# Six buffers of probabilities, pair 0's sine and relu on ScalarE, and a new order of steps, in a decoder layer

### Which function is being tuned?

```python
# x: (32, 56, 128), ctx: (32, 1500, 128); 16 heads of 8
q_proj, k_proj = elu1(q @ proj), elu1(k @ proj)          # linear attention, 32 features
x = layernorm(x + (q_proj @ (k_proj.T @ v)) / (q_proj @ k_proj.sum()) @ w_out + b_out)

qh, kh, vh = x @ Wq.T + bq, ctx @ Wk.T + bk, ctx @ Wv.T + bv
attn = softmax(qh @ kh.T / sqrt(8))                       # (16 heads, 56, 1500) a sequence
x = layernorm(x + (attn @ vh) @ Wo.T + bo)

hidden = x @ W1 + b1                                      # 512 wide
imag = w_imag * sin(theta + hidden * 0.1)
phase = cos(theta) * w_real + sin(theta) * w_imag
x = layernorm(x + relu(hidden + phase * imag * 0.1) @ W2 + b2)
```

### What was edited?

PBUF goes from 4 to 6; the probabilities, which lay in the 4,096 columns of the early features, get a tensor of 6 x 896 columns that the early features share. Pair 0's sine was a polynomial on VectorE, in sixteen instructions, and its relu four instructions of VectorE; both are now done by ScalarE as those of pair 1 are. The load of the table for the sine is a step of its own, `sine_table`, behind the last exponential. All steps stand in a new order. The diff, with the order cut to its start, its middle and its last part:

```diff
@@ -48,7 +48,7 @@
 VT = S // KP // KC
 KVW = FEAT + 1
 ATW = FEAT + G
-PBUF = 4
+PBUF = 6
 WARM, SPARK = 8, 16
 
 ASIDE_BANKS, RING_BANKS, O_BANK = (0, 2), (4, 5, 6), 7
@@ -86,67 +86,68 @@
 
 
 ORDER = """
-    warm.0 kq.0 kq.1 expand exps.0.0 exps.0.1 values shift.0 elu.0.0 exps.1.0 kfeat.0 qfeat.0 K_high.0.0 elu.0.1 shift.1
-    ones.0 fill.4 mask.0 K_full.0.0 fill.0 weight_halves K_high.0.1 divide.0 kfeat.1 elu.1.0 kv.0 split.1.0 copy_a.0 K.0.0
-    attend.0 K_full.0.1 residual.0 rest.0.0 K.0.1 K_high.0.2 turn_a.0 stats.0 copy_x1.0 qbias.0 K_full.0.2 apply.0 split.1.1
...
-    S.0.8
-    S.0.9 M.2.0 M.2.1 M.2.2 M.2.3 PV.0.6 M.2.4 PV.0.7 PV.0.8 M.2.5
-    S.0.10 V.3.0 fill.5 rowmax.1
-    S.0.11 place.1 PV.0.9 stack.2 V_out.3.0 angles_in placed.1 M.2.6 PV.0.10 PV.0.11 M.2.7
-    S.1.0 qmax.2 M.2.8 O.0 rest.2.2
-    S.1.1 V_out.3.1 V.3.1 V.3.2
-    S.1.2 V_out.3.2 PV.1.0 qmax.3
-    S.1.3 coefficient ones.2 M.2.9 M.2.10
-    S.1.4 PV.1.1 PV.1.2 M.2.11 M.2.12
-    S.1.5 M.2.13 PV.1.3
-    S.1.6 M.2.14 rest.3.0 M.2.15 PV.1.4
-    S.1.7 M.2.16 M.2.17 PV.1.5
-    S.1.8 M.2.18 M.2.19
...
-    S.2.7 M.3.14 M.3.15 PV.2.3 M.3.16
-    S.2.8 residual_y.0 Y.0 PV.2.4 stats.2 M.3.17 M.3.18 M.3.19
-    S.2.9 PV.2.5 diag.3 PV.2.6 M.3.20
-    S.2.10 PV.2.7 rowmax.3
-    S.2.11 PV.2.8 apply.2 placed.3 place.3 PV.2.9 PV.2.10
-    S.3.0
-    S.3.1 PV.2.11
-    S.3.2 turn_x2.0 O.2 PV.3.0 PV.3.1 copy_x2.0 turns.0 sine.0
-    S.3.3
-    S.3.4 O.3 hidden.0 ones.3
-    S.3.5 z.0 normalise.1 PV.3.2
-    S.3.6 PV.3.3
-    S.3.7 PV.3.4 relu.0
+    stack.0 expand warm.0 shift.0 kq.0 kq.1 values weight_halves elu.0.0 exps.0.0 elu.0.1 kfeat.0 qfeat.0 mask.0 exps.0.1
+    fill.0 fill.3 kfeat.1 shift.1 copies exps.1.0 elu.1.0 divide.0 kv.0 K_high.0.0 split.1.0 K_full.0.0 K.0.0 residual.0
+    attend.0 rest.0.0 K.0.1 turn_a.0 qbias.0 out.0 stats.0 copy_a.0 apply.0 split.1.1 ones.0 V.0.0 K.0.2 K_high.0.1 kv.1
...
+    S.0.7 M.1.17 PV.0.3 M.1.18 M.1.19 K.3.2 M.1.20 PV.0.4 M.2.0 PV.0.5 rowmax.1 M.2.1 M.2.2 K_high.3.2 K_full.3.2
+    S.0.8 PV.0.6
+    S.0.9 M.2.3 M.2.4 PV.0.7
+    S.0.10 M.2.5 fill.5 M.2.6 angles_in PV.0.8
+    S.0.11 place.1 PV.0.9 PV.0.10 PV.0.11 placed.1 V.3.0 O.0 V_out.3.0 rest.3.0 M.2.7 coefficient
+    S.1.0
+    S.1.1 V_out.3.1 V.3.1 V_out.3.2
+    S.1.2 V.3.2
+    S.1.3 M.2.8 M.2.9 PV.1.0 PV.1.1 M.2.10 M.2.11
+    S.1.4 M.2.12 PV.1.2 PV.1.3 M.2.13
+    S.1.5 M.2.14 M.2.15
+    S.1.6 PV.1.4 M.2.16
+    S.1.7 M.2.17 M.2.18 PV.1.5 M.2.19 qmax.2
+    S.1.8 M.2.20
...
+    S.2.7 M.3.14 PV.2.3 M.3.15 M.3.16 residual_y.0 store.0 stats.2
+    S.2.8 Y.0
+    S.2.9
+    S.2.10 M.3.17 M.3.18 PV.2.4 PV.2.5 M.3.19 M.3.20 PV.2.6 PV.2.7
+    S.2.11 rowmax.3 store.1 placed.3 PV.2.8 diag.3 place.3 PV.2.9 PV.2.10
+    S.3.0 PV.2.11
+    S.3.1 turn_x2.0 apply.2
+    S.3.2 O.2 turns.0 PV.3.0 copy_x2.0
+    S.3.3 PV.3.1
+    S.3.4 hidden.0 O.3
+    S.3.5
+    S.3.6 PV.3.2 PV.3.3
+    S.3.7 PV.3.4
     S.3.8 PV.3.5
-    S.3.9 PV.3.6 store.0
-    S.3.10 residual_y.1 stats.3 PV.3.7
-    S.3.11 PV.3.8 sum.0 apply.3 PV.3.9 PV.3.10 PV.3.11 fill.6 copy_z.1 store.1 biases.0 stats.4 T.1 bias_y.1 biases.1
-    copy_x2.1 apply.4 Z.1 turns.1 Y.1 warm.1 z.1 project.0 turn_x2.1 sum.1 hidden.1 warm.2 warm.3 warm.4 warm.5 stats.5
-    sine.1 warm.6 relu.1 warm.7 warm.8 warm.9 project.1 warm.10 warm.11 warm.12 apply.5 warm.13 warm.14 warm.15
+    S.3.9 PV.3.6
+    S.3.10 PV.3.7
+    S.3.11 PV.3.8 sine_table.0 PV.3.9 normalise.1 PV.3.10 PV.3.11 biases.0 ones.3 fill.6 T.1 bias_y.1 Z.1 z.0 Y.1 warm.1
+    sine.0 residual_y.1 warm.2 warm.3 warm.4 stats.3 project.0 apply.3 sum.0 turn_x2.1 copy_z.1 relu.0 copy_x2.1 stats.4
+    turns.1 hidden.1 warm.5 biases.1 sine.1 warm.6 warm.7 warm.8 z.1 warm.9 warm.10 apply.4 relu.1 warm.11 warm.12 project.1
+    warm.13 warm.14 warm.15 sum.1 stats.5 apply.5
 """
 STEPS = [(kind, *map(int, at)) for kind, *at in (name.split(".") for name in ORDER.split())]
 RING_KINDS = ("K", "V", "M", "place", "T", "Z", "Y", "turn_x2")
@@ -218,9 +219,10 @@
         kT, qT = sb("kT", [P, PAIRS * P]), sb("qT", [P, PAIRS * P])
         v_s = [sb(f"v_s{p}", [P, G, 2, KVW]) for p in range(PAIRS)]
 
-        early = sb("early", [P, 2, 2 * PAIRS, H * FEAT])
+        shared = sb("shared", [P, PBUF * HQ])
+        early = shared[:, 0:4 * PAIRS * H * FEAT].rearrange("p (a b c) -> p a b c", a=2, b=2 * PAIRS)
         e_buf, r_buf = early[:, 0, :, :], early[:, 1, :, :]
-        probs = early[:, :, :, :].rearrange("p a b c -> p (a b c)")[:, 0:PBUF * HQ].rearrange("p (k n) -> p k n", k=PBUF)
+        probs = shared[:, :].rearrange("p (k n) -> p k n", k=PBUF)
         kf = [sb(f"kf{p}", [P, H * FEAT]) for p in range(PAIRS)]
         qf = [sb(f"qf{p}", [P, G, P]) for p in range(PAIRS)]
         kvs = [sb(f"kvs{p}", [P, 2 * G, ATW]) for p in range(PAIRS)]
@@ -333,7 +335,6 @@
         h_ps, turn_ready, whole_ready, frac_ready, sine_ready = (
             sem("h_ps"), sem("turn_ready"), sem("whole_ready"), sem("frac_ready"), sem("sine_ready"))
         turn_by_act = sem("turn_by_act")
-        poly_step = [sem(f"poly_step{h}") for h in range(2)]
         z_ready, hid_ready, f_ps, stored = sem("z_ready"), sem("hid_ready"), sem("f_ps"), sem("stored")
 
 
@@ -518,11 +519,11 @@
                         cut = slice(i * CH, (i + 1) * CH)
                         act.wait_ge(c_loaded[b][0], 16)
                         nc.scalar.copy(c_hl[b][:, 0, cut], c_from[b][:, cut]).then_inc(c_hi[b], 1)
+                    if kind == "sine_table":
+
+                        act.wait_ge(spark_set, 1)
+                        nc.scalar.activation(sine_of_one[:, :], spark[:, 0:1], ACT.Sin)
                     if kind == "copy_z":
-                        if at[0] == PAIRS - 1:
-
-                            act.wait_ge(spark_set, 1)
-                            nc.scalar.activation(sine_of_one[:, :], spark[:, 0:1], ACT.Sin)
                         act.wait_ge(made["Z"], n + 1)
                         nc.scalar.copy(oT[:, at[0], :], ring_bank(("Z", at[0]))[:, 0:P]).then_inc(oT_done, 1)
                     if kind == "copy_x2":
@@ -536,13 +537,13 @@
                             cut = slice(g * P, (g + 1) * P)
                             nc.scalar.activation(turn[:, p, cut], banks[H_BANK[p][1]][:, cut], ACT.Identity, scale=0.1 * INV2PI,
                                                  bias=theta_turns[:, g:g + 1]).then_inc(turn_by_act, 1)
-                    if kind == "sine" and at[0] == PAIRS - 1:
+                    if kind == "sine":
                         p = at[0]
                         for h in range(2):
                             cut = slice(h * FF // 2, (h + 1) * FF // 2)
                             act.wait_ge(frac_ready, 2 * p + h + 1)
                             nc.scalar.activation(sine[:, p, cut], turn[:, p, cut], ACT.Sin, scale=TWO_PI_BELOW).then_inc(sine_ready, 1)
-                    if kind == "relu" and at[0] == PAIRS - 1:
+                    if kind == "relu":
                         p = at[0]
                         for g in range(G):
                             act.wait_ge(z_ready, p * G + g + 1)
@@ -1037,33 +1038,6 @@
                             dve.wait_ge(whole_ready, 2 * p + h + 1)
                             dve.tensor_tensor(turn[:, p, cut], turn[:, p, cut], whole[:, p, cut], ALU.subtract
                                               ).then_inc(frac_ready, 1)
-                    if kind == "sine" and at[0] < PAIRS - 1:
-
-
-                        p = at[0]
-                        halves = [slice(h * FF // 2, (h + 1) * FF // 2) for h in range(2)]
-                        for h, cut in enumerate(halves):
-                            dve.wait_ge(frac_ready, 2 * p + h + 1)
-                            dve.tensor_tensor(whole[:, p, cut], turn[:, p, cut], turn[:, p, cut], ALU.mult).then_inc(poly_step[h], 1)
-                        for h, cut in enumerate(halves):
-                            dve.wait_ge(poly_step[h], 1)
-                            dve.tensor_scalar(sine[:, p, cut], whole[:, p, cut], SINE[-1], None, ALU.mult).then_inc(poly_step[h], 1)
-                        for k, factor in enumerate(SINE[-2:0:-1]):
-                            for h, cut in enumerate(halves):
-                                dve.wait_ge(poly_step[h], k + 2)
-                                dve.scalar_tensor_tensor(sine[:, p, cut], sine[:, p, cut], factor, whole[:, p, cut], ALU.add,
-                                                         ALU.mult).then_inc(poly_step[h], 1)
-                        for h, cut in enumerate(halves):
-                            dve.wait_ge(poly_step[h], len(SINE))
-                            dve.scalar_tensor_tensor(sine[:, p, cut], sine[:, p, cut], SINE[0], turn[:, p, cut], ALU.add, ALU.mult
-                                                     ).then_inc(sine_ready, 1)
-                    if kind == "relu" and at[0] < PAIRS - 1:
-                        p = at[0]
-                        for g in range(G):
```

(52 more changed lines are left out.)

### What does the profiler show before the change?

One profiled execution on the slowest core, in us unless ns is written; L12 is line 12 of the kernel. 1 busy time (PEld: TensorE's weight loads), 2 busy tenths in 40 slices (PEclk: granted clock), 3 DMA queues, 4 the chain that ended last, 5 costly groups with the idle time before them and its releaser, 6 DMA issues.

```text
span 119.0 us, 4125 instructions; the slowest of 8 cores (118.0 to 119.0 us)
## 1 busy us (share of the span) xinstructions
PE 110.5 (93%) x1683; PEld 75.4 (63%) x1683; DVE 93.0 (78%) x241; ACT 79.9 (67%) x126; POOL 49.1 (41%) x56
## 2 busy tenths in 40 slices
PE   6999999999999989998999999899999999985880
PEld 4675688755666566543758666666667676854670
DVE  3237736989999989978989999999986169976751
ACT  4156728946577689989568986788667999900440
POOL 8920086789994996999900000000052000003001
PEclk9999999999999999999999999999999999999999
DMA  2989940070574900027653000000000000000000
GB/s 34 243 234 305 290 174 0 3 258 0 173 212 149 249 0 6 0 68 246 208 159 112 0 6 0 6 0 6 0 8 0 6 6 0 6 0 0 22 6 22
DMA packets 3812, 9.56 MB, mean 80 GB/s; under 512 B 593, under 2 KB 1489, under 8 KB 3794
## 3 DMA queue, kind: packets, MB, share of 16 engines
q1 hardware_dynamic: 3794, 9.30, 26.6%
HBM read 4.56 MB, written 0.13 MB: 39 GB/s over the span
## 4 chain that ended last, share of the span: by engine, by line
PE 60%; DVE 25%; ACT 5%; issue 4%; DMA 3%; POOLq 1%; POOL 0%; ACTq 0%; DVEq 0%
DVE mx L944 15%; PE psum L775 12%; PE psum L758 8%; PE psum L728 8%; PE psum L699 4%; DMA weights_a<-pack_a 3%; PE psum L717 3%; PE psum L693 2%; PE psum L713 2%; PE psum L814 2%; PE psum L618 2%; PE psum L601 2%; PE psum L674 1%; PE psum L625 1%; PE psum L645 1%
## 5 line engine op out<-in xcount | busy, mean ns | idle before, releaser
L944 DVE TENSOR_REDUCE mx<-psum 128x1 f32<-128x500 f32 x84 | 51.7, 671 | 2.2 <-PE psum L728 1.7
L512 ACT ACTIVATE early<-psum 125x896 f32<-125x896 f32 x48 | 41.8, 919 | 9.0 <-PE psum L758 6.7
L407 POOL TENSOR_TENSOR rstd<-std,minus_half 128x1 f32<-128x1 f32 x6 | 3.3, 553 | 53.8 <-DVE std L844 53.5
L728 PE MATMUL psum<-k_hl,q_max 64*128 64x500 f16 (+1 forms) x84 | 23.2, 379 | 0.7 <-ACT k L493 0.4
L775 PE MATMUL psum<-early,v_ext 125*32 125x112 f32 x576 | 20.3, 264 | 0.0
L758 PE MATMUL psum<-q_diag,k_stack 64*128 64x112 f16 x384 | 18.6, 211 | 1.5 <-DVE q_diag L957 0.5
L758 PEld LDWEIGHTS psum<-q_diag,k_stack 64*128 64x128 f16 x384 | 12.3, 95 | 8.4 <-issue 5.4
L775 PEld LDWEIGHTS psum<-early,v_ext 125*32 125x32 f32 x576 | 13.2, 109 | 4.6 <-issue 2.6
L421 POOL TENSOR_TENSOR k_hl<-k,k_hl 128x500 f16<-128x500 f32 x12 | 13.4, 1134 | 1.9 <-ACT k L493 1.9
L486 ACT ACTIVATE k_hl<-psum,weights_b 128x500 f16<-128x500 f32 x12 | 8.1, 677 | 7.3 <-PE psum L699 3.7
L728 PEld LDWEIGHTS psum<-k_hl,q_max 64*128 64x128 f16 (+1 forms) x84 | 6.4, 94 | 8.6 <-issue 2.7
(11 more groups left out here) (155 smaller groups left out, 168.4 us busy)
## 6 DMA issues: line engine op xcount, KB each, us to landing
k_stack<-k_hl SPq DMA_DIRECT2D x24, 187.5 KB, 3.2
c_in<-ctx SPq DMA_DIRECT2D x2, 750.0 KB, 7.0
c_in<-ctx SPq DMA_DIRECT2D x3, 250.0 KB, 6.7
c_hl<-ctx SPq DMA_DIRECT2D x1, 750.0 KB, 11.1
weights_d<-pack_d SPq DMA_DIRECT2D x1, 576.5 KB, 11.7
weights_a<-pack_a SPq DMA_DIRECT2D x1, 328.0 KB, 3.8
weights_c<-pack_c SPq DMA_DIRECT2D x1, 270.0 KB, 7.5
weights_b<-pack_b SPq DMA_DIRECT2D x1, 192.5 KB, 3.9
```

The costliest lines, as they stand in the source:

```text
L512: nc.scalar.activation(probs[0:KP, n % PBUF, :].rearrange("p (h c) -> p h c", h=2), psum[0:KP, pair:pair + 2, 0:HQ // 2], ACT.Exp, scale=SCALE
L728: nc.tensor.matmul(bank[:, 0:CH], q_max[b][part, first:first + P], k_hl[b][part, 0, c * CH:(c + 1) * CH], start=True, stop=True).then_inc( ...
L944: dve.tensor_reduce(mx[:, b, r * KC + c:r * KC + c + 1], ring_bank(step)[:, 0:CH], AX.X, ALU.max).then_inc(mx_done, 1)
```

### How fast was the old version?

| | |
|---|---|
| median of 3 runs | 121.22 us (120.8 to 121.57) |
| the profiled execution | 120.96 us, span 119.0 us on the slowest core |
| TensorE, busy | 110.5 us (93%) |
| VectorE, busy | 93.0 us (78%) |
| ScalarE, busy | 79.9 us (67%) |
| GpSimd, busy | 49.1 us (41%) |
| spans of the 8 cores | 118.0 to 119.0 us |
| granted TensorE clock | 0.997 to 1.0 |

### What was predicted before the run?

VectorE's row maxima were to bound 20 to 77 us, then TensorE and ScalarE to 103 us, then a chain of small steps. Gains of 0.8 us before 77 us and 0.1 at the tail: 121.2 - 0.9 = 120.3 us, range 118.8 to 121.9.

### Faster or slower?

Slower: a run takes 4.2% more time than it did.

The kernel after takes 126.39 us (median of 4 runs, 126.21 to 126.61) against 121.01 us for the kernel before on the same chip: a ratio of 1.042, 95% interval 1.0375 to 1.0465. It is 5.4 us slower. The profiled execution has a span of 124.4 us on the slowest core; the eight cores lie between 122.3 and 124.4 us, and their granted TensorE clock between 0.959 and 0.986, where it was 0.997 to 1.0 before. Now and then an execution takes over 1.5% longer than the fastest of the same kernel, with some cores at a lower granted clock; the ratios leave such executions out.

What follows compares the result with a forecast made beforehand.

Steps and rivals of the forecast that it cites:

- the change adds no work to any engine ahead of the tail: Before the closing chain of single small steps behind the last exponential, no engine gets added work.
- VectorE bounds the kernel from 20 to 77 us: From 20 to 77 us VectorE sets the end with its 84 row maxima, busy 53.5 of 57 us.
- the new order turns idle time of VectorE into a gain of 0.8 us: Before 77 us, VectorE is idle 3.5 us at most; about a quarter, 0.8 us, was to be gained.
- six buffers let ScalarE run further ahead: ScalarE's exponentials, idle 6.7 us for scores, run further ahead of the products; part of the 0.8 us gain.
- taking the sixteen polynomial steps off VectorE is worth nothing where they stood: Between 98 and 103 us ScalarE's exponentials and TensorE set the pace, so removing VectorE's steps there gains nothing.
- the tail moves by 0.2 us at most: Two sines and four relus go into ScalarE's tail, idle 1.8 us before its copy at 105.88; 0.1 us gain taken.
- the weight casts at the start may cost 0.2 us: At the start the weight casts go ahead of pair 0's features, which may cost 0.2 us, inside the range.
- The strongest way to slower: Unready scores or products precede a maximum in TensorE's queue; VectorE loses 0.3 us three or four times: 122.3 us.

### Why was the prediction wrong?

The forecast was 120.3 us, with 118.8 to 121.9 as the range. The kernel took 126.39 us. The step that failed is the one that the change adds no work to any engine ahead of the tail: one cast on VectorE took 3.91 us in place of 0.41, beside GpSimd, and moving one GpSimd memset out of its way took back 3.3 of the 4.2 per cent.

**The main cause** is a collision of two engines that the change of order created. In the old order a cast on VectorE (the high half of sequence 3's context, 128 x 500) ran in 0.41 us in a pause of GpSimd. In the new order it stands behind the row maximum on VectorE, and starts 0.03 us after a GpSimd subtraction of 1.14 us, with a memset of 2.61 us next in GpSimd's queue. It takes 3.91 us, and ends 0.26 us behind the memset. The maxima stop, TensorE waits 3.33 us, and on the slowest core its granted clock falls to the lower of its two levels (0.50, 1.2 GHz) from about 43 to just short of 50 us. With only that memset moved behind the next GpSimd step, the kernel takes 122.71 us (ratio 1.009 to before in place of 1.042), and the cast 1.37 us. Put ahead of the same cast in the old order, the memset makes the cast 1.82 us long and costs some 3.7 us (ratio 1.030).

The Trainium skill, in the page "SBUF — State Buffer", section "Who interferes with whom", says that copies and casts of VectorE can run in a mode that takes the port pair it shares with GpSimd, and that whoever issues first holds it for the whole instruction while the other fully blocks. The traces agree that the cast stands still: 3.91 us beside two GpSimd instructions, 1.37 beside one, 0.41 beside none. A hold of one instruction would have let it through when the subtraction ended, though, and it stood through the memset behind it as well; here the measurement decides. The row maxima read PSUM and stayed at 0.67 us before and after.

**How the 4.2% divide.** With idle matmuls in TensorE's long wait the cast was as slow, but the clock stayed up, and the kernel took 124.54 us (1.027): 1.5% was the low clock behind the long wait. From there to 122.71 us (1.009), 1.8% was the wait itself. The last 1% was the clock again, behind two waits of TensorE of 0.56 and 0.8 us. With the memset moved, it fell on some cores only: on one to five of eight in nine executions, with spans of 119.5 to 121.2 us where the others had at most 119.4. As the time is that of the slowest core, all nine took 122.1 us or more; the tenth, in which no core had the lower clock, took 121.13 us. With both waits filled by five idle matmuls the kernel took 121.08 us (0.998).

The first of these short waits seems to have the same source as the long one. It is 0.34 us longer than in the kernel before (0.56 after 0.22), and ahead of it a scaling on VectorE (128 x 128) is 0.33 us longer (1.28 after 0.95) and ends with a GpSimd subtraction. No run took this collision away. The second wait, 0.8 us, stands behind the cast that still takes 1.37 us.

Point by point:

- That VectorE bounds the kernel from 20 to 77 us: the runs bear it out, and it is why the stall hurt: with the cast 3.5 us longer, the stretch from the first to the second sequence's placed maxima grew from 20.75 to 25.04 us.
- That the change adds no work to any engine ahead of the tail: the step that failed. It holds for the number of instructions, but not for how long they take. VectorE had twenty instructions less, which had taken 6.4 us, and was busy 92.7 us after 93.0; one cast alone grew by 3.5 us, and two instructions near 20 and 22.5 us grew by 1.4 us together. What GpSimd does beside VectorE is no part of the forecast; GpSimd was busy only 41% of the span.
- That the new order turns idle time of VectorE into a gain of 0.8 us: wrong. With the stall shortened and the clock kept up, the whole change measures 0.998 of the kernel before (0.9957 to 1.0005), which is half a microsecond at most. In that run the cast still takes 1 us longer than in the old order; whether the new order would bring something without that microsecond was not tried. ScalarE's idle time ahead of the exponentials, which was to shrink, went from 6.7 to 7.7 us in the kernel as changed.
- That six buffers let ScalarE run further ahead: no gain of their own shows. In the old order they gave 121.34 us, a ratio of 1.0003 (0.997 to 1.0036); in the new order they were not tried alone.
- That taking the sixteen polynomial steps off VectorE is worth nothing where they stood: the traces fit, as from the last placed maxima to the end of the exponentials it is 11.55 us in both kernels. No run moves the sine and relu alone.
- That the tail moves by 0.2 us at most: right, 16.41 us before, 16.34 after, from the load of the table to the end of the span.
- That the weight casts at the start may cost 0.2 us: no cost shows. With the clock kept up, the first sequence's maxima were placed at 40.73 us, and at 40.87 in the kernel before.
- The strongest way to slower was that VectorE loses 0.3 us in three or four places, to work not yet ready in TensorE's queue, 122.3 us. It came the other way round: TensorE waited for VectorE. And the forecast prices a wait at its own length. A wait of 3.33 us in place of 0.80, 2.5 us more, cost 3.7 us, since the clock fell behind it.

### What carries over to other kernels?

When an order of steps changes, look at which GpSimd instruction runs beside each copy or cast of VectorE between SBUF tensors, in the trace of before and in the new order; a light engine can stop a much busier one. A long memset that nobody waits for belongs beside instructions of VectorE that read PSUM (in the kernel before, this one ran beside row maxima, which stayed at 0.67 us), or behind the next short step that somebody waits for. When TensorE has to wait for another engine, price the clock behind the wait as well as the wait, and on eight cores take the price from the core that fares worst.

### What did the runs show of the hardware?

- A VectorE cast that stands still beside one GpSimd instruction can be passed by the next: it started 0.03 us after a subtraction, and did not get through when that ended at 41.09 us but only behind the memset that had started at 41.02. In the kernel before with the memset moved ahead of the subtraction, the cast did get through between them (end at 40.15 us, the memset's at 39.88), and the subtraction took 1.30 us in place of 1.13. A scaling on VectorE got through between two subtractions in a row (it ended at 31.60 us, the first subtraction at 31.52). Why these differ stays open.
- In three kernels the cast ended 0.26 or 0.27 us behind the last GpSimd instruction that held it: behind the memset (41.02 + 2.61 = 43.63 us, the cast at 43.89), behind the subtraction alone (40.23 + 1.14 = 41.37, the cast at 41.64), and behind the memset ahead of a subtraction (39.88 and 40.15).
- A wait of TensorE of only 0.56 us lowered the clock on some cores of a program and left it on others: in one execution two cores had 0.72 from 31 to 37 us and six had 1.00, with the same wait on all of them. With a wait of 0.22 us in the same place, in the profiled execution of the kernel before, all eight had 1.00.
- Idle matmuls in a wait (two, three or fifteen of them, in waits of 0.56, 0.8 and 3.33 us) kept the clock at its upper level behind it; two and three together took the kernel with the memset moved from 122.71 to 121.08 us.
